# VectorE copies the second V tile of an attention batch at the front of its step instead of after the row maxima

## The edit

In step 1 of each batch VectorE issues the copy of the second V tile (with its wait for the V matmuls) first, ahead of the low part of the transposed probabilities (`pt_split`) and of the row maxima (`row_max`). Before, it stood behind both. The copy, its operands and its semaphores are the same. The split of the first V tile in step 0 stays where it was.

```diff
                     stats_too = isinstance(b.hg, int) and b.hg == GROUPS - 1 and not b.first and not b.end
+                    if h == 1:
+                        v_split(b, 1)
                     if later_step:
                         pt_split(*step_before(b, h))
                     row_max(b, h)
-                    if h < TPB:
-                        v_split(b, h)
+                    if h == 0:
+                        v_split(b, 0)
+                    elif h == 1:
+                        pass
                     elif b.end:
                         if h == GH - 1:
                             add_output(b.prev(), 0)
```

## The computation

```python
q = jnp.einsum('bpd,hde->bphe', x, W_Q) + b_Q          # x: (16, 256, 512)
k = jnp.einsum('bpd,hde->bphe', x, W_K) + b_K
v = jnp.einsum('bpd,hde->bphe', x, W_V) + b_V
scores = jnp.einsum('bqhe,bkhe->bhqk', q, k) / ATTN_SCALE
scores = jnp.where(causal, scores, IGNORE)
attn = jax.nn.softmax(scores, axis=-1)
z = jnp.einsum('bkhe,bhqk->bqhe', v, attn)
out = jnp.einsum('bqhe,hed->bqd', z, W_O) + b_O
...
```

## Where the time went without the edit

| what | before |
|---|---|
| time, median of 3 runs | 2834.83 us (2834.72 to 2836.89) |
| the profiled execution, its own time | 2837.33 us |
| its span in the profile | 2835.2 us |
| TensorE (PE) matmul busy | 2737.5 us, 97% |
| VectorE (DVE) busy | 1545.4 us, 55% |
| ScalarE (ACT) busy | 1213.4 us, 43% |
| chain that ended last, TensorE's share | 71% |
| mean granted TensorE clock | 0.992 |

### One profiled run, no edit

How to read it: one execution, slowest core, us unless ns; L and a number is a source line. 1 busy time by engine, 2 the same in 40 slices (tenths; PEclk the granted TensorE clock), 3 DMA queues, 4 the chain that set the end, 5 groups by cost and what they waited for, 6 DMA issues and landing times.

```text
span 2835.2 us, 51056 instructions
## 1 busy us (share of the span) xinstructions
PE 2737.5 (97%) x17266; PEld 2445.7 (86%) x17266; DVE 1545.4 (55%) x4206; ACT 1213.4 (43%) x3742; POOL 395.6 (14%) x282
## 2 busy tenths in 40 slices
PE   8999999999999999999999999989899989999998
PEld 7999998899999899999999999979788877888876
DVE  5444446544444644444555555556688876444344
ACT  5444445444444544444554444435333322232231
POOL 3112120101101010110101010015312200000000
PEclk9999999999999999999999999999899999999999
DMA  4111111000001100000110000013100012000000
GB/s 149 34 50 33 45 46 64 30 19 28 19 28 33 65 29 19 28 19 29 55 41 28 19 28 19 11 64 119 45 22 30 30 52 71 15 15 15 15 15 30
DMA packets 45433, 106.57 MB, mean 38 GB/s; under 512 B 5168, under 2 KB 13616, under 8 KB 45104
## 3 DMA queue, kind: packets, MB, share of 16 engines
q1 hardware_dynamic: 45360, 105.62, 11.3%
HBM read 97.21 MB, written 8.39 MB: 37 GB/s over the span
## 4 chain that ended last, share of the span: by engine, by line
PE 71%; issue 20%; DVE 6%; ACT 2%; POOL 1%; DMA 0%; DVEq 0%; POOLq 0%; ACTq 0%
PE psum L516 21%; PE psum L517 21%; PE psum L518 21%; PE psum L561 3%; PE psum L572 2%; PE psum L552 2%; DVE psum L1137 1%; DVE v_all L1128 1%; PE psum L623 1%; ACT pt_hi L900 1%; DVE y_raw L1403 1%; PE psum L728 1%; DVE y_raw L1397 0%; DVE negmax L1137 0%; DVE xn L1275 0%
## 5 line engine op out<-in xcount | busy, mean ns | idle before, releaser
L516 PE MATMUL psum<-x_hi,w_hi 128*128 128x256 f32 x2048 | 600.8, 293 | 8.5 <-DVE w_lo L1107 8.5
L517 PE MATMUL psum<-x_lo,w_hi 128*128 128x256 f32 x2048 | 580.1, 283 | 1.3 <-issue 1.3
L518 PE MATMUL psum<-x_hi,w_lo 128*128 128x256 f32 x2048 | 581.0, 284 | 0.0
L516 PEld LDWEIGHTS psum<-x_hi,w_hi 128*128 128x128 f32 x2048 | 392.3, 192 | 8.5 <-POOLq L403 8.5
L517 PEld LDWEIGHTS psum<-x_lo,w_hi 128*128 128x128 f32 x2048 | 392.6, 192 | 1.7 <-issue 1.7
L1152 DVE TENSOR_TENSOR pt_lo<-psum,pt_hi 128x256 fp32r<-128x256 f32 x256 | 108.7, 424 | 519.2 <-ACT pt_hi L900 519.2
L518 PEld LDWEIGHTS psum<-x_hi,w_lo 128*128 128x128 f32 x2048 | 391.5, 191 | 0.0
L814 PE MATMUL psum<-xt_hi,f_w 128*128 128x512 f32 x704 | 277.4, 394 | 7.9 <-DVE xt_lo L1256 6.2
L412 POOL CAST x_hi<-x_raw 128x1024 fp32r<-128x1024 f32 x63 | 65.6, 1041 | 1544.8 <-PE psum L518 1537.1
L899 ACT COPY pt_all<-psum 128x128 f32<-128x128 f32 x256 | 68.4, 267 | 496.0 <-PE psum L561 495.9
L814 PE MATMUL psum<-xt_lo,f_w 128*128 128x512 f32 x704 | 275.7, 392 | 0.0
(11 more groups left out here) (167 smaller groups left out, 6644.9 us busy)
## 6 DMA issues: line engine op xcount, KB each, us to landing
x_raw<-in_xT SPq DMA_DIRECT2D x64, 512.0 KB, 3.5
w_raw<-in_w_attn SPq DMA_DIRECT2D x64, 256.0 KB, 2.8
ctx_raw<-in_ctxT SPq DMA_DIRECT2D x32, 512.0 KB, 3.3
w_abs<-in_w_abs SPq DMA_DIRECT2D x64, 132.0 KB, 2.1
f_raw<-in_w_ffn SPq DMA_DIRECT2D x33, 256.0 KB, 2.8
acc<-in_x SPq DMA_DIRECT2D x16, 512.0 KB, 4.8
out<-y SPq DMA_DIRECT2D x32, 256.0 KB, 2.1
wgo_raw<-in_w_gate SPq DMA_DIRECT2D x1, 1024.0 KB, 4.8
```

The source lines that it names most:

```text
L516: pe.matmul(out_ap, lh, rh, start=first, stop=False, skip_group_check=True)
L517: pe.matmul(out_ap, lh, rl, start=False, stop=False, skip_group_check=True)
L518: return pe.matmul(out_ap, ll, rh, start=False, stop=last, skip_group_check=True)
```

## Timing with the edit

Run time went down by 1.4%.

| what | before | after |
|---|---|---|
| median | 2835.74 us (4 runs, 2834.72 to 2836.89) | 2797.36 us (4 runs, 2793.68 to 2800.0) |
| ratio, 95% interval | | 0.9864 [0.9847, 0.9881] |
| span of the profiled execution | 2835.2 us | 2797.1 us |
| TensorE matmul busy | 2737.5 us | 2721.6 us |
| VectorE busy | 1545.4 us | 1552.4 us |

The change saved 38.4 us, 1.4%. VectorE is no less busy than before. TensorE does the same work, and yet its recorded busy time fell by 16 us: in the step 1 shown here it was recorded busy for 7.37 of 7.71 us before and for all of 7.12 us after, and 62 times this 0.25 us is 15.5 us. The records reach into a stall and are longer behind it.

What follows compares the result with a forecast made beforehand. The prediction took TensorE to bound the attention, with its largest wait on VectorE's copy of the second V tile. Removing 62 x 0.59 = 36.6 us took 2834.8 to 2798.2 us; it predicted 2798 us, range 2794 to 2808 us.

Steps and rivals of the forecast that it cites:

- The other side: VectorE, step 1: front copy delays low part, row maxima, normalisation until transposes wait; 2842 us, called unlikely, slower 0.02.
- the sum: Attention, step 1: removing the 0.59 us stall in 62 batches saves 36.6 us, from 2834.8 to 2798.2 us.

## Review

### Why the prediction was right

The prediction was 2798 us in a range of 2794 to 2808; 2797.4 us was measured, against 2835.7 before, a ratio of 0.9864 [0.9847, 0.9881]. That the two lie within 1 us is in part luck: the four runs after the change go from 2793.7 to 2800.0 us.

**The cause: TensorE waited for the copy.** A batch goes through four steps, one head each. In step 1 of all batches but the first TensorE lost about 0.59 us because its first `mix` matmul (V times the transposed probabilities) waited for VectorE's copy of the second V tile. The prediction held that, and that this is all the change acts on. That is shown. With the copy at the front of the step and a second copy of the same tile at its old place, the kernel took 2797.3 us while the mix waited for the front copy, and 2834.5 us when it waited for the second. The instructions and their order were the same in both; the place of the signal alone is worth 37.2 us. That VectorE gets done sooner with its part of the step is worth nothing: the extra copy in its old place left the gain whole. And with VectorE's order untouched, the wait put off to the product that reads the copied tile brought the kernel before to 2806.6 us, three quarters of the gain.

**The price of a stall: 0.59 us, not 0.34.** The profile shows 62 waits of 0.34 us, 21.3 us in all. The prediction took the length of the step instead, 7.71 us with the stall against 7.12 us without it in the next step, which has matmuls of the same number and shapes, and got 62 x 0.59 = 36.6 us. After the change both steps last 7.12 us. The difference lies at both ends of the idle time. From the start of the last matmul before the stall to the start of the first one after it, the kernel before took 609.94 - 609.32 = 0.62 us, where 0.12 is the spacing in the stream: 0.50 us lost, of which the recorded end of the earlier matmul hides 0.16. The first matmul after the stall then took 0.22 us to the next one instead of 0.12; 0.50 and 0.10 make 0.60.

```profile
609.20 0.19 PEld L518 LDWEIGHTS psum<-x_hi,w_lo 128*128 128x128 f32 x1
609.32 0.28 PE L518 MATMUL psum<-x_hi,w_lo 128*128 128x256 f32 x1
609.94 0.19 PEld L516 LDWEIGHTS psum<-pt_hi,v_hi 128*128 128x128 f32 x1 [0.54 <-issue]
...
610.16 0.28 PE L517 MATMUL psum<-pt_lo,v_hi 128*128 128x256 f32 x1
```

The Trainium skill, page "TensorE: Matmul & The Clock Gate", section "Step-by-step: what each phase is for", says that in a stream the drain of one matmul overlaps the filling of the next, which a matmul standing alone cannot hide; the 0.10 us more behind the stall fit that. They do not prove it, for the trace has a second candidate: in the stream the load of a matmul's weights starts 0.12 us ahead of it (609.20 and 609.32), and behind the stall both start at 609.94. No run separates the two. The Trainium skill, page "Perfetto Trace Analysis", section "Tensor Engine Instruction (MATMUL, LD_WEIGHTS)", says that a matmul's end is estimated in the profile; that fits the 0.16 us, but no run here measured it by itself.

**The copy finds room at the front.** The prediction put it from 607.3 to 608.0 us in a step whose low part of the probabilities starts at 608.20. In the corresponding step after the change it ends 0.21 us before the low part starts, and the low part starts 0.77 us after the step's first score matmul, against 0.78 before. The low part and the row maxima kept their places in the step, to 0.02 us, in all batches but the first. There VectorE was still busy with the low parts of weights, the copy did stand ahead of work that was due, and the low part started 0.60 us after the copy did. TensorE waited 1.59 us for it, less than the 2.17 us idle at this place in the kernel before:

```profile
25.95 0.68 DVE L1128 COPY v_all<-psum 128x512 f32<-128x512 f32 x1
26.55 0.41 DVE L1152 TENSOR_TENSOR pt_lo<-psum,pt_hi 128x256 fp32r<-128x256 f32 x1
27.01 0.39 PE L516 MATMUL psum<-pt_hi,v_hi 128*128 128x256 f32 x1 [1.59 <-DVE pt_lo L1152]
```

**The other side did not come.** The feared case was a copy that holds up the low part, the row maxima and the normalisation until the transposes wait. It has more room than the 0.2 us at the front: with the copy between the low part and the row maxima, which pushes the maxima 0.6 us back, the kernel took 2797.8 us, the same as with the full move. A delay of the low part itself was not tried in the other batches.

**What the sum left out.** The wait list counts 62 of 64 batches. In the last batch the same stall stands under another name, with 0.32 us, and its step 1 lasted 6.13 us before and 5.60 after. Over all batches but the first, step 1 took 484.1 us before and 447.2 after, 36.9 us less, close to the 36.6 of the sum. From the end of the attention on nothing changed: 945.2 us before and 945.7 after. The 38.4 us measured have an interval of 33.7 to 43.4 us, so the 1.5 us between needs no cause of its own. In the two profiled executions the first batch adds 1.9 us (its step 1 lasted 9.34 us before and 7.44 after), but this is not shown to be the change's: with the wait put on the second copy this step lasted 7.44 us as well, in a kernel of 2834.5 us, and with the second copy not waited for and with the copy between the low part and the row maxima it lasted 8.77 and 9.70 us, in kernels of 2797.3 and 2797.8 us.

### What to carry to other kernels

Where an engine with a dense stream waits for another, look for the place of the signal, not for the load of the engine that gives it: here VectorE did as much work as before, and moving one copy ahead of work with slack was worth 1.4%, moving the wait to the instruction that reads the data 1.0%. Price a short stall of TensorE by the length of a whole step against a like step without the stall; the idle time that the profile shows was little more than half of it.

### What the runs showed of the hardware that was not expected

The clock of TensorE fell behind one pause in some executions and not in others, and not along with the change. The pause is the one before the first mix of the first batch. In the kernel before, that mix came 2.45 us after the matmul before it (27.81 - 25.36). Behind it the granted clock was 0.52 for 3 us, near the lower level of 1.2 GHz, and the 256-column matmuls came every 0.21 us instead of 0.12. In the changed kernel the pause was 1.87 us (27.01 - 25.14) and the clock stayed at 1.00. The other four kernels show that this difference cannot be put down to the change. First the pause in the kernel before, then the six profiled executions:

```profile
25.36 0.28 PE L518 MATMUL psum<-x_hi,w_lo 128*128 128x256 f32 x1
...
27.81 0.36 PE L516 MATMUL psum<-pt_hi,v_hi 128*128 128x256 f32 x1 [2.17 <-issue]
```

| profiled execution of | pause, start to start | granted clock behind it | step 1 of the first batch | median time |
|---|---|---|---|---|
| the kernel before | 2.45 us | 0.52 | 9.34 us | 2835.7 us |
| the changed kernel | 1.87 us | 1.00 | 7.44 us | 2797.4 us |
| a second copy, not waited for | 2.14 us | 0.50 | 8.77 us | 2797.3 us |
| a second copy, waited for | 1.79 us | 1.00 | 7.44 us | 2834.5 us |
| the wait at the product that reads the copy | 2.44 us | 1.00 | 8.84 us | 2806.6 us |
| the copy between low part and row maxima | 2.72 us | 0.50 | 9.70 us | 2797.8 us |

Nor does the length of the pause alone sort them: behind 2.44 us the clock stayed up, behind 2.14 us it fell. Each row is one execution, and why the clock fell in three of them stays open. The four fences give the window view of the kernel before, of the one after, and of the kernels with a second copy not waited for and waited for (stretch, us, then busy us and instructions of PE, PEld, DVE, ACT and POOL, the granted clock, the DMA share, GB/s).

```profile
28.20:31.20 3.00, 3.00 (x17) 3.00 (x16) 1.41 (x5) 0.91 (x3) 0.00 (x0) 0.52 0.89 246
```

```profile
27.50:30.60 3.10, 2.33 (x19) 1.89 (x17) 1.92 (x8) 2.96 (x14) 0.00 (x0) 1.00 0.85 266
```

```profile
28.33:31.33 3.00, 3.00 (x16) 2.81 (x14) 1.73 (x6) 1.98 (x9) 0.00 (x0) 0.50 0.84 242
```

```profile
28.00:31.00 3.00, 2.19 (x19) 1.96 (x18) 1.69 (x6) 1.95 (x8) 0.00 (x0) 1.00 0.92 276
```

A difference of this kind at the start of one execution should not be added to the account of a change.
